# Seven block rows in place of four in a pairwise bilinear kernel, with eight split slots in place of six

## The diff under test

The block of rows that every new field meets has seven rows in place of four. The first pairs are still those among the first four fields. Fields 4, 5 and 6 then meet all fields ahead of them (4, 5 and 6 pairs), each later field meets seven rows (7 pairs for each), and rows 7 to 14 are walked one by one as before. The rings of the high and low split fields have eight slots each. The set of pairs, the bytes moved and the work on each pair stay the same.

```diff
 PAIRS = [(i, j) for i in range(FIELDS) for j in range(i + 1, FIELDS)]
-BLOCK_ROWS = 4
-WALK = [(i, j) for i in range(BLOCK_ROWS) for j in range(i + 1, BLOCK_ROWS)]
-WALK += [(i, j) for j in range(BLOCK_ROWS, FIELDS) for i in range(BLOCK_ROWS)]
+HEAD_ROWS = 4
+BLOCK_ROWS = 7
+WALK = [(i, j) for i in range(HEAD_ROWS) for j in range(i + 1, HEAD_ROWS)]
+WALK += [(i, j) for j in range(HEAD_ROWS, FIELDS) for i in range(min(j, BLOCK_ROWS))]
 WALK += [(i, j) for i in range(BLOCK_ROWS, FIELDS) for j in range(i + 1, FIELDS)]
...
-SPLIT_SLOTS = 6
+SPLIT_SLOTS = 8
...
-HEAD_ROWS = BLOCK_ROWS
...
 X_LOADS = [(min(FIRST_USE[j] + 1, FIRST_AS_ROW[j] - 1 if j < FIELDS - 1 else N), True, j)
-           for j in range(BLOCK_ROWS, FIELDS)]
+           for j in range(HEAD_ROWS, FIELDS)]
```

## The computation

```python
row_idx, col_idx = np.triu_indices(16, k=1)      # 120 pairs i < j
p = emb_inputs[:, row_idx]                       # (4096, 120, 256), float32
q = emb_inputs[:, col_idx]
out = jnp.einsum('bpe,pef->bpf', p, weight) * q + bias
```

## The kernel as it stood

| what | value |
|---|---|
| time, median of 3 runs | 346.89 us (346.82 to 347.47) |
| the profiled execution, its own time | 345.56 us |
| its span, slowest core (core 5) | 344.0 us |
| TensorE matmul busy | 333.6 us, 97% |
| VectorE, ScalarE, GpSimd busy | 62%, 48%, 42% |
| mean DMA rate over the span | 300 GB/s, 103.20 MB |
| split of one row on VectorE, high part and low part | 976 ns and 1313 ns |
| size of one store, one load of two weights, one field | 512.0 KB each |

### One profiled run, no edit

The page is one execution under the profiler, slowest core; times in us unless marked ns, Lnnn a source line. Parts: engine busy times, 40 slices in busy tenths (PEclk is TensorE's granted clock), DMA queues, the critical chain, the costliest instruction groups (busy, mean ns, idle before and its releaser), DMA issues.

```text
span 344.0 us, 4767 instructions; the slowest of 8 cores (338.2 to 344.0 us)
## 1 busy us (share of the span) xinstructions
PE 333.6 (97%) x1465; PEld 272.1 (79%) x1465; DVE 215.0 (62%) x222; ACT 165.5 (48%) x249; POOL 144.3 (42%) x64
## 2 busy tenths in 40 slices
PE   7999999999999999998999999999999999999994
PEld 4788888888778777776888888888888888888884
DVE  3898565643655364557658548567566676766794
ACT  3375634444364345455555554544554444545444
POOL 0155443432534243446444353554526435253620
PEclk9999999999999999999999999999999999999998
DMA  6999999999999999999999999998997999988546
GB/s 178 293 319 337 317 297 330 331 323 312 318 326 324 319 316 326 333 327 320 332 302 321 341 331 308 317 287 272 288 315 253 311 312 268 319 256 283 208 183 245
DMA packets 29689, 103.20 MB, mean 300 GB/s; under 512 B 3296, under 2 KB 3936, under 8 KB 29664
## 3 DMA queue, kind: packets, MB, share of 16 engines
q1 hardware_dynamic: 29232, 102.50, 93.6%
q10 hardware_dynamic: 432, 0.39, 0.4%
HBM read 39.97 MB, written 62.91 MB: 299 GB/s over the span
## 4 chain that ended last, share of the span: by engine, by line
PE 61%; DMA 27%; DVE 4%; issue 2%; ACT 2%; SPq 2%; POOL 1%; DVEq 0%; ACTq 0%; POOLq 0%
PE xw L306 61%; DMA out<-result 18%; DMA w_raw<-weight 5%; DMA w_raw<-w_head 3%; DVE product L259 2%; ACT result L375 2%; SPq L156 1%; POOL w_lo L292 1%; DVE w_hi L214 1%; SPq L166 0%; DVE x_lo L238 0%; ACT x_hi L349 0%; SPq L185 0%; DVE chunk_product L277 0%; SPq L182 0%
## 5 line engine op out<-in xcount | busy, mean ns | idle before, releaser
L375 ACT ACTIVATE result<-product,bias_sb 128x512 f32<-128x512 f32 x239 | 159.7, 716 | 166.8 <-DMA out<-result 83.9
L292 POOL TENSOR_TENSOR w_lo<-w_raw,w_hi 128x1024 fp32r<-128x1024 f32 (+1 forms) x60 | 144.1, 2401 | 186.5 <-DVE w_hi L214 186.5
L306 PE MATMUL xw<-x_hi,w_lo 128*128 128x512 f32 (+1 forms) x482 | 187.7, 390 | 3.8 <-POOL w_lo L292 1.6
L259 DVE TENSOR_TENSOR product<-xw,x_raw 128x1024 f32<-128x1024 f32 (+1 forms) x121 | 145.2, 1209 | 72.9 <-ACT result L375 41.1
L306 PE MATMUL xw<-x_hi,w_hi 128*128 128x512 f32 (+1 forms) x482 | 187.0, 389 | 1.2 <-ACT x_hi L361 1.2
L306 PE MATMUL xw<-x_lo,w_hi 128*128 128x512 f32 (+1 forms) x482 | 186.9, 388 | 0.0
L306 PEld LDWEIGHTS xw<-x_hi,w_lo 128*128 128x128 f32 x482 | 90.5, 188 | 26.4 <-issue 8.2
L306 PEld LDWEIGHTS xw<-x_hi,w_hi 128*128 128x128 f32 x482 | 90.3, 188 | 20.4 <-issue 1.9
L306 PEld LDWEIGHTS xw<-x_lo,w_hi 128*128 128x128 f32 x482 | 90.4, 188 | 18.5
L214 DVE CAST w_hi<-w_raw 128x1024 fp32r<-128x1024 f32 (+2 forms) x65 | 42.9, 659 | 49.1 <-DMA w_raw<-weight 43.5
L238 DVE TENSOR_TENSOR x_lo<-x_raw,x_hi 128x1024 fp32r<-128x1024 f32 x14 | 18.4, 1313 | 3.0 <-ACT x_hi L349 2.4
(11 more groups left out here) (4 smaller groups left out, 0.5 us busy)
## 6 DMA issues: line engine op xcount, KB each, us to landing
out<-result SPq DMA_DIRECT2D x118, 512.0 KB, 12.5
w_raw<-weight SPq DMA_DIRECT2D x56, 512.0 KB, 13.2
x_raw<-x SPq DMA_DIRECT2D x15, 512.0 KB, 15.7
w_raw<-w_head SPq DMA_DIRECT2D x7, 256.0 KB, 8.7
out<-result SPq DMA_DIRECT2D x3, 256.0 KB, 3.4
x_raw<-x_first SPq DMA_DIRECT2D x2, 256.0 KB, 4.4
w_raw<-w_first ACTq DMA_DIRECT2D x2, 128.0 KB, 4.6
out<-result SPq DMA_DIRECT2D x1, 128.0 KB, 2.9
```

The costliest lines, as they stand in the source:

```text
L259: nc.vector.tensor_tensor(product[:, u % PRODUCT_SLOTS, halves, rows], xw[:, u % PSUM_SLOTS, halves, rows], x_raw[:, j, halves, rows], ALU ...
L292: nc.gpsimd.tensor_tensor(w_lo[:, split, k], w_raw[:, raw, k], w_hi[:, split, k].bitcast(F32), ALU.subtract).then_inc(w_split, 1)
L306: done = nc.tensor.matmul(xw[:, u % PSUM_SLOTS, half, rows], w[:, n % WEIGHT_SLOTS, k, f], xs[:, row, k, rows], start=start and t == 0, st ...
L375: added = nc.scalar.activation(result[:, u % RESULT_SLOTS, half, rows], product[:, u % PRODUCT_SLOTS, half, rows], ACT_IDENTITY, bias=bias ...
```

## On the chip

Change in run time: -1.4%.

The kernel with seven block rows took 342.28 us (median, 341.77 to 343.66), beside 347.18 us (346.82 to 347.88) for the kernel before in the same comparison: a ratio of 0.9863, 95% interval 0.9829 to 0.9897, or 4.9 us less. The profiled execution took 341.77 us against 345.56 us before.

The account below looks back on a forecast made before the run. TensorE sets the pace, except the DMA while new fields arrive. Of 6.0 us lost, 1 and 1.5 us were kept back, a 3.5 us gain (slowest core 344.0 to about 340.5); forecast 343.4 us, range 341.0 to 346.0.

Parts of the forecast that it names:

- 6.0 us of missing matmuls: Slowest core, 80 to 160 us: 328 matmuls where its pace gives 355; most of the 6.0 us should come back.
- a remainder of DMA shortage: In the block with seven rows: 1 us left for shortage, since 318 GB/s asked is close to the supply.
- a core that is late for another reason: At the end of the span: 1.5 us left, as core 7 ended at 342.2 us with a lower mean clock.
- the forecast of the longest span: Slowest core's end: from 344.0 to about 340.5 us, a gain of 3.5 us.
- the field loads move into the part from 200 to 320 us: No bytes vanish: field loads move into the later part, where the DMA share was 0.91.
- The way to the other side: Splits of rows 4 to 6 in the block: two more 1.2 us waits, no DMA relief, about 349.3 us; slower 0.07.

## Review

### Why the prediction was right

**The main cause.** The change makes the kernel 4.9 us faster because it spreads the loads of new fields over more pairs. With four rows each pair in the block asked for 896 KB in the 2.71 us that its 12 matmuls take, 338.6 GB/s, while the DMA delivered about 322 GB/s. Weights landed late and TensorE starved: on the slowest core 328 matmuls between 80 and 160 us where its pace gives 355. With seven rows a pair asks for 841 KB, 318 GB/s, and the same core makes 354. It is the bytes and not the order of the pairs: with the old order and the fields' loads cut to half the bytes, the kernel took 342.35 us, the same as after the change; with the new order and extra loads that bring a pair back to 896 KB it took 354.6 us.

The shortage grew with time: in steps of 20 us core 5 made 90, 90 and 90 matmuls from 20 to 80 us, then 87, 84, 82 and 81. That the loads issued nine units ahead hid it at first fits these counts, and no run varied that lead. One core of the kernel before, core 3, lost nothing, though its DMA too brought less than a pair asks for: 331 GB/s from 20 to 80 us and 326 from 80 to 160, against 322 and 321 on core 5. These 0.9 MB more are one pair's bytes, and core 5 fell about two pairs behind; the rest of that difference is not accounted for.

**The loss was read right.** The prediction read 6.0 us of missing matmuls on the slowest core and expected most of it back. All eight cores now make 354 to 355 matmuls in that stretch, and the longest span fell from 344.0 to 340.2 us. A block of five rows asks for 329 GB/s and took 344.87 us, between the two.

**The terms left over were mis-sized a little.** The prediction kept back 1 us for a remainder of DMA shortage and 1.5 us for a core that is late for another reason, as one with a lower mean clock had been. The remainder turned out to be next to nothing in the matmul counts: core 4 made 531 between 80 and 200 us, the others 532 to 534. The late core is there, without the lower clock: in the first 20 us the cores made 69 to 76 matmuls, all at a granted clock of 1.00, a difference of 7 or 1.6 us, and the spans differ by 1.8 us, with the core of 69 as the last. So 2.5 us were kept back and 1.8 us found, for one of the two reasons only: that the forecast of the longest span, 340.5 us, came within 0.3 us of the 340.2 measured is partly luck.

The time fell by more than was forecast, 4.9 us against 3.5, to 342.28 us where 343.4 was forecast. The profiled spans fell by 3.8 us; the medians fell by 4.9, because the profiled execution of the kernel before (345.56 us) was 1.6 us faster than that kernel's median of 347.18, and the one after only 0.5 us faster than its own. The term of 6.0 us was read from an execution that was shorter than the others of that kernel, so it was too small for them.

**One reading was off, at no cost.** The prediction had the field loads move into the part from 200 to 320 us, where the DMA share was 0.91. On core 5 the last field is asked for at 200.2 us, before the change at 134.1: the loads moved mostly into the stretch up to 200 us, where the DMA stays full (share 1.02 from 160 to 200 us, before and after). TensorE made 178 matmuls there, against 177 before.

**The way to the other side did not open.** It was that the splits of rows 4 to 6, now inside the block, would each hold up VectorE's products as one had for 1.2 us. VectorE makes them between 39 and 78 us on core 5, and there TensorE loses nothing: all eight cores made 265 or 266 matmuls from 20 to 80 us, against 265 to 267 before, and no wait for a product is left on any core. With weights on time VectorE is ahead of TensorE and has time for a split; between 80 and 160 us it waits 19.4 us for TensorE on core 5. The eight split slots had no part in the gain by themselves: with only them the kernel took 347.15 us, ratio 0.9992 (0.9970 to 1.0013).

**The supply was taken from the trace.** At a DMA share of 1.03 to 1.04 the cores got 321 to 326 GB/s between 80 and 160 us before the change. The Trainium skill, page "HBM Reference", section "Specifications (TRN2)", gives about 358 GB/s for each core. By that figure, as an estimate, 338.6 GB/s would have fitted and four rows would have cost nothing; the measurement decides.

**Counts told more than busy time.** On core 5 between 80 and 160 us matmul busy went from 76.57 to 80.00 us with the change (4%), weight-load busy from 60.48 to 66.25 (10%), and matmuls done from 328 to 354 (8%). The Trainium skill, page "Perfetto Trace Analysis", section "Identifying the Most-Contended Engine", says that matmul busy share does not measure well how close TensorE is to its peak, and names the busy share of the weight loads as one of two measures to use instead. The trace agrees: the weight loads come nearer to the count.

### What to carry to other kernels

Work out, stage by stage, the bytes that one unit of work asks for over the time that the bound engine takes for it, and set it against the rate that the trace shows where the DMA share is full; a mean over the span (300 GB/s here) hides a stage that asks for too much. Where the order of the work is free, choose it so that one-time loads are spread out just enough to bring the tightest stage under that rate: here 318 GB/s against 322 was enough, and 329 was not. The margin is thin, since after the change single cores got as little as 320 GB/s between 80 and 160 us. Count finished matmuls per stretch, and compare cores that lost with a core that did not.

### What the runs showed of the hardware

The rate at a full DMA share was not the same for all cores, and it differed within couples of neighbouring cores. In the profiled execution of the kernel with seven rows and extra loads that bring a pair back to 896 KB, from 20 to 80 us, cores 0 and 1 got 318 and 302 GB/s, 2 and 3 got 323 and 311, 4 and 5 got 317 and 310, 6 and 7 got 317 and 308, and in each couple the second ended 2.2 to 6.0 us after the first. In another execution of the same kernel the spans of 0 and 1 were 352.6 and 345.3 us, those of 4 and 5 were 351.8 and 343.0 us: the late core can be either of the two. The Trainium skill, "HBM Reference", "Specifications (TRN2)", says that the two cores of a domain share its bandwidth; one core that takes more of a shared rate would fit these numbers if the couples are such domains, but no run here had one core alone, so the cause stays open.

A TensorE that had just stood idle also lost clock in at least two places of that execution. Core 0, in stretches of 10 us (TensorE busy and matmuls, granted clock, DMA share, GB/s):

```profile
110.00:120.00 10.00, 7.68 (x28) 0.83 1.00 313
120.00:130.00 10.00, 10.00 (x45) 1.00 1.00 349
```

It stood idle for 2.3 us, in one wait for a weight's split, and the granted clock was 0.61 from 116 to 118 us and 0.53 from 118 to 120, as the wait ended and after it, between stretches at 1.00 (2.4 GHz); so for most of these 4 us the clock was at its lower level of 1.2 GHz. The 10 us made 28 matmuls where the next 10 made 45: 17 fewer, 3.8 us at 0.226 us each, for 2.3 us of waiting. On core 7 a wait of 2.3 us before 237.5 us was followed by a granted clock of 0.77 from 240 to 245 us, and TensorE, busy all the time, made 19 matmuls there and 24 in the next 5 us. Core 1 too had a wait of 2.3 us between 20 and 240 us and kept a mean granted clock of 1.000, so what decides it stays open. Waiting for weights can cost more than the wait itself.
